# Chosen-token attention in the program block of the two stages before it, its reciprocal root by Newton steps, its first rows made during the last local tiles, and two VectorE steps made earlier

### What does this kernel compute?

```python
x = x + tanh(g_xattn) * cross_attention(layernorm(x), ctx_768)      # 4 x 1024 rows of 256, 16 heads, 77 keys
# g_ffn: local windowed attention on every row, heavy attention on chosen rows
light = local_attn(_ln(x, ln_w, ln_b), Wqkv, Wout_l)                # windows of 64, 8 heads
sq, iq = route(x, rt_q, 128); skv, ikv = route(x, rt_kv, 256)       # 50 steps, then top_k
heavy = heavy_attn(x[br, iq], x[br, ikv], skv, gamma, Wq, Wkv, Wout_h, null_kv)   # per batch row: 128 queries, 256 keys and a null key
out = null_q everywhere, out.at[br, iq].set(heavy)
x = x + tanh(g_ffn) * (out + light)
# inside the last step:
def _layernorm / _rms: row statistics over 256; _rms divides by the row's norm and multiplies by gamma
```

### What was edited?

The chosen stage loses its own block: its engine programs follow the local ones in the same block, with semaphores in place of the boundary. Its small loads and memsets are issued at the start of the local stage. The statistics of the gathered rows are taken one tile earlier each; the reciprocal root is ten VectorE Newton steps in tile slot 8 of the last batch row in place of Ln and Exp on ScalarE and a correcting step on VectorE; the first three rows of tiles are normalised right after it, and transposed and scaled in slot 10, ahead of the last local output product. Besides, the local deviations of three batch rows move from slot 1 to the end of slot 0 of the last cross row, and the first batch row's local tiles 4 and 5 are normalised in slot 9 of the last cross row and no longer behind the deviations and routing products at the start of the local stage.

```diff
@@ cross_attention, vector, batch_row
-                    if last and t == 1:
-                        li.deviations(dve, 0, 0, (B - 1) * TB)
@@
                     if last and t == TB + 1:
                         li.scale_shift(dve, 0, 2)
                         li.scale_shift(dve, 0, 3)
+                        li.normalise(dve, 0, HB)
+                        li.normalise(dve, 0, HB + 1)
                         li.low(dve, 0, 2)
                         li.low(dve, 0, 3)
@@
                     if t == 0:
                         low_u(b, t)
+                        if last:
+                            li.deviations(dve, 0, 0, (B - 1) * TB)
@@ windowed_attention, sync
+            sp.dma_start(k["gam"][:], d["gamma"]).then_inc(null_loaded, 16)
+            sp.dma_start(k["nk"][:], d["null_k"]).then_inc(null_loaded, 16)
+            sp.wait_ge(zeroed, 2)
+            for h in range(H):
+                sp.dma_start(k["NV"][h:h + 1, DH * h:DH * (h + 1)], d["null_v"][h:h + 1, :]).then_inc(null_loaded, 16)
@@ windowed_attention, gpsimd
+            pool.wait_ge(k["cross_pv"], NT)
+            pool.memset(k["NK"][:], 0.0).then_inc(zeroed, 1)
+            pool.memset(k["NV"][:], 0.0).then_inc(zeroed, 1)
@@ windowed_attention, scalar
-            act.wait_ge(scale_step, 2)
-            act.activation(hB[:], hA[:], ACT.Ln, scale=float(4 ** LIFT)).then_inc(lns, 1)
-            act.wait_ge(lns, 1)
-            act.activation(hC[:], hB[:], ACT.Exp, scale=-0.5).then_inc(lns, 1)
@@ windowed_attention, vector, batch_row
                 if first:
                     scores_of_rows()
-                li.normalise(dve, b, HB)
-                li.normalise(dve, b, HB + 1)
+                else:
+                    li.normalise(dve, b, HB)
+                    li.normalise(dve, b, HB + 1)
@@
-                    if t == TB + 1 and last:
-                        dve.tensor_scalar(hA[:], k["xmv"][:, :, 1], EPS, TINY, ALU.add, ALU.mult).then_inc(scale_step, 1)
-                        dve.wait_ge(scale_step, 1)
-                        dve.tensor_tensor(hA[:], hA[:], k["xmv"][:, :, 1], ALU.max).then_inc(scale_step, 1)
+                    if t == TB + 2 and last:
+                        chosen["scale_turned"](dve, 0)
@@
-                    if stage == "name" and 3 <= t < 3 + G // 2:
-                        dve.wait_ge(x_gathered, 32 * (t - 2))
+                    if stage == "name" and 2 <= t < 2 + G // 2:
+                        dve.wait_ge(x_gathered, 32 * (t - 1))
                         ...
+                    if stage == "name" and t == TB:
+                        dve.tensor_scalar(hA[:], k["xmv"][:, :, 1], EPS, TINY, ALU.add, ALU.mult).then_inc(scale_step, 1)
+                        dve.wait_ge(scale_step, 1)
+                        dve.tensor_tensor(hA[:], hA[:], k["xmv"][:, :, 1], ALU.max).then_inc(scale_step, 1)
+                        dve.wait_ge(scale_step, 2)
+                        rsqrt_newton(dve, k["scl"][:], hA[:], hB[:], scale_step, 2)
+                        chosen["first_rows"](dve)
@@
-            dve.wait_ge(lns, 2)
-            dve.wait_ge(scale_step, 2)
-            dve.tensor_scalar(hC[:], hC[:], float(2 ** LIFT), None, ALU.mult).then_inc(scale_step, 1)
-            dve.wait_ge(scale_step, 3)
-            rsqrt_step(dve, k["scl"], hC, hA, hB, scale_step, 3)
@@ windowed_attention, tensor, slot t
+                    if last and t == TB + 2:
+                        chosen["turn"](pe, 0)
                     if v >= 0:
@@ chosen_attention (first_rows, scale_turned and turn as before, now functions that the local stage calls)
-        block = stack.enter_context(nc.Block())
@@ gpsimd
+            pool.wait_ge(k["scale_step"], 2 + RSQRT_STEPS)
             normalise(1)
+            pool.wait_ge(k["z_stored"], 16 * NT)
@@ vector
-            for j in range(3):
-                ins = dve.tensor_scalar(xn[:, 0, j], X[:, j], mv[:, j, 0:1], scl[:, j:j + 1], ALU.subtract, ALU.mult)
-            ins.then_inc(xn_first, 1)
-            scale_turned(0)
             values(0)
-            scale_turned(1)
+            scale_turned(dve, 1)
@@ tensor
-            turn(0)
+            pe.wait_ge(k["hw_loaded"], 16 * 3)
             queries_keys(0)
             values(0)
-            turn(1)
-            pe.wait_ge(null_loaded, 16 * H)
+            turn(pe, 1)
+            pe.wait_ge(k["null_loaded"], 16 * (H + 2))
             pe.wait_ge(null_placed, 2)
+            pe.wait_ge(k["z_made"], NT)
             score(0)
@@ build_program
             @block.tensor
             def _(pe):
-                for part in (cross, local):
-                    part[4](pe)
-        chosen_attention(nc, k, ps, d)
+                cross[4](pe)
+                local[4](pe)
+                chosen["engines"][3](pe)
```

More of the change, by code:

```diff
@@ L43 @@
 TINY = (1e-12 / C ** 0.5) ** 2
-LIFT = 30
 G = 3 * B
@@ L693, in cross_attention, with windowed_attention @@
         return sync, gpsimd, scalar, vector, tensor
[L696 to L705, removed]
 def update_slot(b, t, n):
     return (b * TB + t) * 3 + n
-def windowed_attention(nc, k, ps, d, li, sems):
+def windowed_attention(nc, k, ps, d, li, chosen, sems):
     XR, MV, ident, tg, sraw, IDX, X = k["XR"], k["MV"], k["ident"], k["tg"], k["sraw"], k["IDX"], k["X"]
@@ L743, in windowed_attention @@
         bst = s.sb("wbst", [P, 2, 6])
-        hA, hB, hC = (s.sb(n, [P, G]) for n in ("hA", "hB", "hC"))
+        hA, hB = s.sb("hA", [P, G]), s.sb("hB", [P, G])
         S, D, Wt, J, V_key, LT, EQ = (s.sb(f"r{n}", [P, SEG]) for n in ("S", "D", "Wt", "J", "V", "LT", "EQ"))
@@ L769, in windowed_attention @@
         pT, pTe = s.sb("wpT", [P, H, P]), s.sb("wpTe", [P, HP, P])
+        k["gam"], k["nk"], k["NK"], k["NV"] = s.sb("gam", [P, CC]), s.sb("nk", [P, HP]), s.sb("NK", [P, HP * H]), s.sb("NV", [H, IN])
         bank_v, bank_o = ps[6], ps[7]
@@ L773, in windowed_attention @@
         z_stored, hw_loaded, x_stats = s.sem("z_stored"), s.sem("hw_loaded"), s.sem("x_stats")
-        scale_step, lns = s.sem("w_scale_step"), s.sem("w_lns")
+        scale_step, zeroed, null_loaded = s.sem("w_scale_step"), s.sem("w_zeroed"), s.sem("w_null_loaded")
         out_stored = [s.sem("out_stored_0"), s.sem("out_stored_1")]
@@ L781, in windowed_attention @@
         projected, z_made, out_made = s.sem("w_projected"), s.sem("z_made"), s.sem("out_made")
+        k["scale_step"], k["zeroed"], k["null_loaded"], k["hw_loaded"] = scale_step, zeroed, null_loaded, hw_loaded
+        k["z_made"], k["z_stored"], k["out_stored"] = z_made, z_stored, out_stored
         GROUPS = [(half, kind, m) for half in range(2) for kind in "qkv" for m in range(4)]
@@ L1193, in batch_row @@
                         keep(2 * t + 1)
-                    if stage == "name" and 3 <= t < 3 + G // 2:
-                        dve.wait_ge(x_gathered, 32 * (t - 2))
-                        for g in (2 * t - 6, 2 * t - 5):
+                    if stage == "name" and 2 <= t < 2 + G // 2:
+                        dve.wait_ge(x_gathered, 32 * (t - 1))
+                        for g in (2 * t - 4, 2 * t - 3):
                             dve.bn_stats(bst[:, g % 2], X[:, g]).then_inc(x_stats, 1)
-                        for g in (2 * t - 6, 2 * t - 5):
-                            dve.wait_ge(x_stats, 4 * (t - 3) + 2)
+                        for g in (2 * t - 4, 2 * t - 3):
+                            dve.wait_ge(x_stats, 4 * (t - 2) + 2)
                             dve.bn_aggr(k["xmv"][:, g], bst[:, g % 2]).then_inc(x_stats, 1)
-                        dve.wait_ge(x_stats, 4 * (t - 2))
+                        dve.wait_ge(x_stats, 4 * (t - 1))
+                    if stage == "name" and t == TB:
[5 more added lines that the diff above has]
+                        chosen["first_rows"](dve)
             batch_row(0, "descend", first=True)
@@ L1419, in windowed_attention, with chosen_attention @@
         return sync, gpsimd, scalar, vector, tensor
-def chosen_attention(nc, k, ps, d):
+def chosen_attention(nc, k, ps, d, sems):
     ident, tg, IDX, X, mv, scl = k["ident"], k["tg"], k["IDX"], k["X"], k["xmv"], k["scl"]
@@ L1426, in chosen_attention @@
     with ExitStack() as stack:
-        s = Space(nc, stack, "chosen")
+        s = Space(nc, stack, "chosen", sems)
         s.sb("weights", [P, 3 * CC * IN + HP * C])
         Z, out_rows = s.sb("Z", [P, B, C]), s.sb("out_rows", [P, B, C])
-        gam = s.sb("gam", [P, CC])
         xn, xT = s.sb("xn", [P, 2, 3, C]), s.sb("xT", [P, CC, 3 * P])
         QT, KT, V = s.sb("QT", [P, HP, P]), s.sb("KT", [P, HP, NKV]), s.sb("V", [P, 2, 2, IN])
-        NK, nk, NV = s.sb("NK", [P, HP * H]), s.sb("nk", [P, HP]), s.sb("NV", [H, IN])
         E, e0 = s.sb("E", [P, 2, H, NKV]), s.sb("e0", [P, H])
@@ L1447, in p_bank @@
             return ps[4 + g % 2]
-        loaded, null_loaded, z_gathered, scattered = (s.sem(n) for n in (
-            "h_loaded", "null_loaded", "z_gathered", "scattered"))
-        pool_once = s.sem("pool_once")
```

(80 more changed lines are left out.)

### What did one profiled run look like?

The page is one execution under the profiler, slowest core; times in us unless marked ns, Lnnn a source line. Parts: engine busy times, 40 slices in busy tenths (PEclk is TensorE's granted clock), DMA queues, the critical chain, the costliest instruction groups (busy, mean ns, idle before and its releaser), DMA issues. The chain is left out here.

```text
span 914.3 us, 20083 instructions
## 1 busy us (share of the span) xinstructions
PE 836.4 (91%) x7374; PEld 728.4 (80%) x7374; DVE 515.4 (56%) x1496; ACT 521.5 (57%) x2092; POOL 254.6 (28%) x217
## 2 busy tenths in 40 slices
PE   8999989998999898898999989998999899968996
PEld 6789978997998798677887778877888678856774
DVE  2668867765766577534444354544875645534553
ACT  2588667758775786365664565545663265623332
POOL 1223213312432343012430143301442036751000
PEclk9999999999999999898999999999999999979998
DMA  9601100010000011100010000100011012220000
GB/s 266 221 31 35 37 12 24 35 35 0 35 35 24 12 37 35 46 1 1 32 41 24 2 13 25 47 13 1 13 37 47 2 58 89 71 64 1 6 7 11
DMA packets 31686, 34.92 MB, mean 38 GB/s; under 512 B 4144, under 2 KB 29808, under 8 KB 31600
## 3 DMA queue, kind: packets, MB, share of 16 engines
q1 hardware_dynamic: 29920, 30.80, 10.2%
q0 software_dynamic: 960, 2.62, 0.9%
q10 hardware_dynamic: 720, 0.39, 0.2%
HBM read 16.50 MB, written 13.11 MB: 32 GB/s over the span
## 5 line engine op out<-in xcount | busy, mean ns | idle before, releaser
L403 ACT ACTIVATE cross_probs<-psum,cross_mx 128x77 f32<-128x77 f32 x512 | 159.1, 359 | 58.5 <-DVE cross_mx L491 58.4
L848 POOL TENSOR_TENSOR window_E<-window_E,window_wrc 128x768 f32<-128x768 f32 x64 | 92.6, 1466 | 271.4 <-DVE window_wrc L1186 264.5
L323 POOL TENSOR_TENSOR cross_probs<-cross_probs,cross_rc 128x1232 f32<-128x1232 f32 x32 | 72.4, 2262 | 222.2 <-DVE cross_rc L557 222.2
L403 ACT ACTIVATION_READ_ACCUMULATOR cross_probs<-psum,cross_mx 128x1 f32 x512 | 123.2, 241 | 0.0
L895 ACT ACTIVATE window_E<-psum,window_wmx 128x192 f32<-128x192 f32 x256 | 103.7, 441 | 30.0 <-DVE window_wmx L1132 30.0
L684 PE MATMUL psum<-cross_Uhi,cross_pThi 128*128 128x256 f32 x320 | 93.3, 292 | 5.4 <-DVE cross_pTlo L499 5.4
L684 PE MATMUL psum<-cross_Ulo,cross_pThi 128*128 128x256 f32 x320 | 90.6, 283 | 0.0
L684 PE MATMUL psum<-cross_Uhi,cross_pTlo 128*128 128x256 f32 x320 | 90.6, 283 | 0.0
L1374 PE MATMUL psum<-window_WoT,window_OT 128*128 128x256 f32 x256 | 64.0, 394 | 3.9 <-ACT window_lnc L868 2.2
L1132 DVE TENSOR_REDUCE window_wmx<-psum 128x4 f32<-128x768 f32 x64 | 58.2, 951 | 15.8 <-PE psum L1306 14.7
L684 PEld LDWEIGHTS psum<-cross_Uhi,cross_pThi 128*128 128x128 f32 x320 | 61.2, 191 | 7.2 <-issue 4.8
(11 more groups left out here) (253 smaller groups left out, 1973.4 us busy)
## 6 DMA issues: line engine op xcount, KB each, us to landing
all_XR<-x SPq DMA_DIRECT2D x4, 1024.0 KB, 13.1
x_rows<-cross_x1b SPq DMA_DIRECT2D x32, 128.0 KB, 1.7
all_XR<-cross_x1b SPq DMA_DIRECT2D x32, 128.0 KB, 2.0
z_rows<-all_XR SPq DMA_DIRECT2D x32, 128.0 KB, 1.7
out<-window_outb SPq DMA_DIRECT2D x32, 128.0 KB, 1.7
window_Wst<-WqkvT SPq DMA_DIRECT2D x1, 1536.0 KB, 6.2
cross_WqT<-xWqT SPq DMA_DIRECT2D x1, 1024.0 KB, 13.7
cross_Wo<-xWo SPq DMA_DIRECT2D x1, 1024.0 KB, 14.6
```

The source lines that it names most:

```text
L323: pool.tensor_tensor(pr, pr, cols(rc[:, t % 2], M), ALU.mult).then_inc(probs_made, 1)
L403: ins = act.activation(probs[:, t % 4, at], banks_s[j][:, M * hd - c0:M * (hd + 1) - c0], ACT.Exp, bias=mx[:, t % 2, hd:hd + 1], accum_out ...
L848: pool.tensor_tensor(e, e, cols(rc[:, t % 2, 4 * g:4 * g + 4], 3 * W), ALU.mult).then_inc(probs_made, 1)
```

### How long did it take before?

| what | us |
|---|---|
| median of 3 runs (lowest, highest) | 915.08 (907.3, 915.15) |
| profiled execution, its span | 916.1, 914.3 |
| mean granted TensorE clock, share of full speed | 0.966 |
| TensorE busy in the span | 836.4 (91%) |
| last local output product on TensorE | 806.31 to 808.30 |
| chosen rows' scale factors done on VectorE | 810.53 |
| the three row operations of the chosen block on VectorE | 811.92 to 815.90 |
| first query product of the chosen stage | 818.20 |
| 13 small VectorE operations for the local deviations, three batch rows, in the last cross row | 298.56 to 301.44 |
| the same for the last batch row, at the start of the local stage, with the two products behind it | 370.22 to 373.25 |

### Faster or slower?

New time over old: 0.9844, so faster.

| | before | after |
|---|---|---|
| median, us (lowest to highest) | 913.1 (907.3 to 915.15) | 899.79 (897.99 to 900.91) |
| ratio, 95% interval | | 0.9844 (0.9805 to 0.9882) |
| profiled execution, span | 916.1, 914.3 | 899.91, 898.1 |
| mean granted TensorE clock | 0.966 | 0.976 |
| TensorE busy | 836.4 | 828.4 |

The change made the kernel about 1.5% faster: the medians lie 13.3 us apart, and their quotient, 0.9854, is within the interval. 898.5 us was forecast, 16.7 under a median of 915.1. Thirteen more runs of the kernel before, taken beside the experiments, had a median of 914.16 us (903.86 to 919.84); three of them, 917.5 and more, were slow executions, and without these the median is 913.1.

The account below looks back on a forecast made before the run. TensorE was taken to set the time; 9.6 + 2.3 + 5.7 - 0.6 - 0.3 = 16.7 us saved, 915.1 to about 898.5 us, range 891 to 905 (faster 0.94, within 1% 0.04, slower 0.02).

Parts of the forecast that it names:

- 9.6 us sooner: End of the local stage: first query product at about 808.6 and not 818.20, its preparation moved into slots 8 and 10.
- 2.3 us more: First chosen-token products: at 2.4 GHz the query products take 1.78 us, not 3.78, plus a little on the keys.
- forecast saving: Whole kernel: 16.7 us, from 915.1 to about 898.5 us; faster was given 0.94.
- Start of the local stage: Local tile 4 ready early: 3.9 us of wait and 2.2 of clock go, 0.4 given back, 5.7 gained.
- The deviations in the last cross row: Deviations in slot 0 hold the next h tile and its maxima, not the U halves; wait moves ahead, 0.6 us lost.
- the sum: Whole kernel: 9.6 + 2.3 + 5.7 - 0.6 - 0.3 = 16.7 us saved.
- Late tiles: Earlier waits for gathers are absorbed but for 0.3 us lost.

### Why was the prediction right?

The main cause of the gain is that the first chosen rows were made while TensorE still had local work. Predicted: the first query product of the chosen-token stage starts as soon as the last local output product ends, 9.6 us sooner, and the first products run at full clock, 2.3 us more. Measured: TensorE's gap of 9.9 us (808.30 to 818.20) is nil after the change, the first query, key and value products take 8.7 us in place of 11.0, and the stretch from the last local output to the first chosen output shrinks by 12.3 us, 47.01 to 34.75. Taken back step by step, that is 8.5 us for rows, transposes and gamma product in the last local tiles, 2.1 for scale factors made before the last tiles end, and 1.7 for the block boundary; the last two rest on one pair of traces each, and a part of both (0.75 and 0.55) is the row operations themselves, which took 3.98 us before, 3.43 with only the boundary gone and 2.68 with the scale factors early too, always beside GpSimd. In the medians, putting the row work back costs 5.3 us. With the scale factors back as well, so that only the boundary is gone at this place while tile 4 and the deviations stay where the change put them, the time cannot be told from that of before (ratio 1.0, 0.9963 to 1.0036). By the stretches it should be 4 to 5 us lower; that kernel's profiled run had a lower clock in the local stage, and why is not shown.

The forecast time is nearer than the forecast saving. 898.5 us is within 1.3 us of 899.79, but the saving was 16.7 us by forecast (915.1 less 16.7 is 898.4, put as about 898.5) and 13.3 between the medians. Of these 3.4 us, 2.0 come with the kernel before, whose median is now 913.1 where the forecast started from 915.1. The two profiled executions differ by 16.2.

**Start of the local stage.** Predicted: 5.7 us for tile 4 normalised early (3.9 of wait, 2.2 of clock, less 0.4). Measured: 5.6 us, 65.53 to 59.96. Undoing that step alone brings the 3.89 us wait back and makes the way from the last output tile of cross attention to a product behind all of this 4.8 us longer (18.84 against 14.05 us; 19.73 in the kernel before). So 3.9 us of wait and about 1 of clock are shown by the undoing, and in the kernel before the low clock cost about 1 us more than in the undoing.

**The deviations in the last cross row.** Predicted: 13 small VectorE operations for the local deviations, moved one tile slot earlier, only move a wait of TensorE ahead, and 0.6 us is lost. The direction was right and this term of the sum was mis-sized: it costs 2.3 us (29.65 to 31.99), and with this move alone undone it is 29.65 again and the kernel takes 895.84 us. TensorE waits 5.5 us for the next h tile, normalised input rows (1.0 before), and still 1.4 for the U halves, operands split in a high and a low part (3.9 before), 2.0 us more in all. In their old place the thirteen operations had taken 2.9 us. In the new one they took from 296.49 to 301.01, 4.5 us, with GpSimd at work beside the first of them: a 128x24 operation took 0.85 us that takes 0.18 in the kernel before, where GpSimd is idle. This one and the two behind it (0.54 and 0.67 us, 0.19 and 0.21 before) each ended 0.04 to 0.07 us after a GpSimd instruction did, and the eight behind them, after the end of GpSimd's work at 299.00, took 0.21 us each as before. The Trainium skill (GPSIMD Engine Reference, 1. Specifications) says that the SBUF interfaces are shared with VectorE, with contention for instructions that have two SBUF inputs or run in a 2-port mode. For the operation with two inputs the trace agrees (0.85 us); which mode the others ran in no run here shows.

**Late tiles.** Predicted: 0.3 us lost to earlier waits for gathered rows. Measured: 0.3 us, but elsewhere. The waits for gathers were absorbed (7.25 us between local outputs there, before and after); the interval between the third last and the second last local output, where VectorE now makes the Newton steps and the rows, grows from 5.44 to 5.77 us. It is 5.72 and 5.55 in the other two traces with this code and 5.51 with the rows made behind the last tile, so the size hit is in part luck.

**What was not in the sum.** About 3 us between the first and last local output are the granted clock and not the change. The page by windows of the kernel before, at the first tiles of the second batch row:
```profile
546.00:551.00 5.00, 3.17 (x43) 2.61 (x34) 2.56 (x7) 4.96 (x17) 0.76 (x2) 0.85 0.08 26
551.00:556.00 5.00, 4.57 (x48) 3.70 (x48) 1.67 (x8) 1.35 (x8) 1.06 (x1) 0.81 0.08 26
```
and of the kernel after, the same work:
```profile
545.00:550.00 5.00, 3.17 (x19) 2.68 (x20) 2.56 (x7) 4.97 (x18) 0.29 (x1) 1.00 0.08 26
550.00:555.00 5.00, 4.57 (x90) 3.97 (x89) 1.96 (x10) 1.48 (x6) 3.22 (x3) 1.00 0.09 30
```
TensorE is busy 3.17 us in both, so it pauses alike (1.83 us at most), but the clock (0.85 and 0.81 against 1.00) fell in one and not in the other; from the first to the second local output of that batch row it is 11.57 us against 9.88. The longer ways between batch rows give 0.9 and 0.8 us more, at 0.94 against 0.97 (57.57 and 56.63 us, 61.74 and 60.93). The changed kernel with the deviations back has 11.57 there too, with the same program in that stage, and 379.80 us for the whole stage against 372.71. Against that stand 1.5 us more up to the first x1 tile, which scatters from 58.30 to 61.47 over the six traces. So 898.5 against 899.79 is near partly by luck: the loss in the cross row was 1.7 us larger than forecast, the clock in the local stage gave 3 us that no term foresaw, and the start of the comparison moved by 2 us.

### What carries over to other kernels?

At a seam between stages, look for the gap on the bounding engine and list what stands in it; the work itself in there (8.5 us here) can be worth far more than the block boundary (1.7). Move it into slots where the engine that does it idles, and check who else uses the engine in the new slot: thirteen small VectorE operations, the first of them beside GpSimd, cost 4.5 us and not 2.9, and in front of the next tile's input they stall TensorE as surely as where they stood. Compare short stretches between matching instructions when one kernel's times scatter by more than the effect, and look at the clock in each: over a whole stretch one undone move seemed worth 3.6 us, because the clock at its other end happened to be higher, and over the part that held the step 4.8.

### What did the runs show of the hardware?

The granted clock varies between executions of the same work: a pause of 1.83 us was followed by eight output products in 3.62 us in the kernel before, with a clock of 0.66 over 5 us, and in 1.97 us in the kernel after, with a clock of 1.00. Thirteen runs of one kernel ranged over 16 us; the fastest (903.86) had a mean granted clock of 0.983 and the slowest (919.84) 0.961. The Trainium skill (TensorE: Matmul & The Clock Gate, Part 1) calls the number of products that run cold at a kernel's start run-variable; the traces agree (the part up to the first x1 tile took 58.44 us at a clock of 0.97 and 61.47 at 0.92, with the same program) and show it in the middle of a kernel too (9.88 or 11.57 us from the first to the second local output of the second batch row).

Three VectorE row operations of 128x256 took 1.06 us together with GpSimd idle, 2.68 to 3.98 us beside it, the slowest single one 2.108 us where an undisturbed one took 0.407.
